# Second feed-forward layer in fp32r parts, softmax in place and both ends of the program rearranged, in a vision-tower kernel

**Profiler page.** The page is one execution under the profiler, slowest core; times in us unless marked ns, Lnnn a source line. Parts: engine busy times, 40 slices in busy tenths (PEclk is TensorE's granted clock), DMA queues, the critical chain, the costliest instruction groups (busy, mean ns, idle before and its releaser), DMA issues.

```text
span 451.5 us, 12210 instructions
## 1 busy us (share of the span) xinstructions
PE 406.3 (90%) x4968; PEld 373.0 (83%) x4968; DVE 243.0 (54%) x645; ACT 206.3 (46%) x416; POOL 91.2 (20%) x122
## 2 busy tenths in 40 slices
PE   2995878887999999999999999999999999779967
PEld 2995766776899989998999899989998999658856
DVE  0124235676474947495749464947494746763220
ACT  0022434553557354735483548354835483345321
POOL 3005303131122212220222022202220221211000
PEclk9999797996999999999999999999999999958969
DMA  7996035425244414441444044405440444200000
GB/s 242 383 313 234 0 91 132 104 72 145 48 123 96 96 29 119 102 102 26 117 101 108 22 121 97 113 22 122 98 109 22 99 99 107 63 13 1 26 0 23
DMA packets 43688, 44.47 MB, mean 98 GB/s; under 512 B 27008, under 2 KB 35728, under 8 KB 43632
## 3 DMA queue, kind: packets, MB, share of 16 engines
q1 hardware_dynamic: 42144, 42.72, 36.2%
q10 hardware_dynamic: 1456, 0.95, 0.8%
q0 software_dynamic: 32, 0.02, 0.1%
HBM read 20.11 MB, written 15.23 MB: 78 GB/s over the span
## 4 chain that ended last, share of the span: by engine, by line
PE 77%; DVE 7%; ACT 6%; DMA 4%; issue 3%; SPq 1%; ACTq 0%; POOL 0%; POOLq 0%; DVEq 0%
PE post_ps L826 11%; PE post_ps L812 9%; PE pre_ps L692 9%; PE pre_ps L678 9%; PE post_ps L785 9%; PE ot_ps L764 7%; PE s_ps L734 5%; PE pt_ps L746 4%; PE pre_ps L711 4%; PE pre_ps L709 3%; ACT qr_sb L889 2%; PE pre_ps L635 2%; DMA arena_r<-in_pix 2%; ACT q_sb L891 2%; PE post_ps L635 1%
## 5 line engine op out<-in xcount | busy, mean ns | idle before, releaser
L576 POOL TENSOR_TENSOR arena_p<-arena_p,precip 85x340 f32<-85x340 f32 x64 | 48.0, 751 | 235.3 <-DVE precip L1124 235.3
L919 ACT ACTIVATE arena_p<-shifted 85x340 f32<-85x340 f32 x64 | 30.3, 484 | 76.9 <-DVE shifted L1113 76.8
L1122 DVE TENSOR_REDUCE psums<-arena_p 85x4 f32<-85x340 f32 x64 | 31.3, 490 | 46.4 <-ACT arena_p L919 46.4
L785 PE MATMUL post_ps<-w_o,arena_o 128*114 128x192 f32 (+1 forms) x288 | 51.9, 336 | 0.8 <-ACT arena_o L937 0.8
L826 PE MATMUL post_ps<-w_out,hid 128*114 128x192 f32 (+1 forms) x288 | 51.2, 330 | 1.5 <-ACT hid L949 1.5
L785 PEld LDWEIGHTS post_ps<-w_o,arena_o 128*114 128x114 f32 (+1 forms) x288 | 47.8, 184 | 1.0 <-issue 1.0
L826 PEld LDWEIGHTS post_ps<-w_out,hid 128*114 128x114 f32 (+1 forms) x288 | 45.8, 178 | 2.5 <-ACT hid L949 2.0
L764 PE MATMUL ot_ps<-arena_p,arena_v 85*32 85x85 f32 x1536 | 36.2, 243 | 8.6 <-ACT arena_p L928 5.9
L764 PEld LDWEIGHTS ot_ps<-arena_p,arena_v 85*32 85x32 f32 x1536 | 29.8, 112 | 15.5 <-issue 9.6
L928 ACT COPY arena_p<-pt_ps 85x340 f32<-85x340 f32 x64 | 28.0, 437 | 30.8 <-PE pt_ps L746 30.2
L709 PE MATMUL pre_ps<-p_sb,qr_sb 64*64 64x127 f32 x512 | 36.1, 280 | 4.0 <-DVE x_lo L1074 1.4
(11 more groups left out here) (110 smaller groups left out, 845.6 us busy)
## 6 DMA issues: line engine op xcount, KB each, us to landing
r_scratch<-arena_r SPq DMA_DIRECT2D x64, 127.0 KB
arena_r<-r_scratch SPq DMA_DIRECT2D x32, 212.5 KB
arena_v<-v_tiles SPq DMA_DIRECT2D x16, 240.0 KB
arena_v<-in_w SPq DMA_DIRECT2D x4, 576.0 KB, 11.1
arena_v<-v_tiles SPq DMA_DIRECT2D x16, 144.0 KB
arena_r<-in_pix SPq DMA_DIRECT2D x2, 768.0 KB, 7.8
r_scratch<-arena_r SPq DMA_DIRECT2D x32, 43.7 KB
out_h<-y_sb SPq DMA_DIRECT2D x16, 85.5 KB
```

The source lines that it names most:

```text
L576: nc.gpsimd.tensor_tensor(probn[:, buf], prob[:, buf], precip[:, buf].unsqueeze(2).to_broadcast([T, HH, T]), ALU.mult).then_inc(probn_done, 1)
L785: last = nc.tensor.matmul(bank[0:rows, 0:D], ot_sb[:, c, t0:t0 + rows], w_o[:, c, :], start=(c == 0), stop=(c == OC - 1))
```

**Starting point.**

- time, median of 3 runs: 452.54 us (452.34 to 452.86)
- profiled execution: time, span: 453.28 us, 451.5 us
- TensorE busy: 406.3 us (90%), 4968 instructions
- VectorE busy: 243.0 us (54%)
- ScalarE busy: 206.3 us (46%)
- GpSimd busy: 91.2 us (20%)
- chain that ended last: TensorE 77%, VectorE 7%, ScalarE 6%, DMA 4%, issue 3%
- mean granted TensorE clock: 0.955

**Reference program.**

```python
h = tokens(images)                                # (32, 85, 192), three patch sizes + cls
h = h + attn(layernorm(h))                        # softmax(content + rel) @ v @ Wo + bo
h = h + gelu(layernorm(h) @ in_weight.T + in_bias) @ out_weight     # 192 -> 768 -> 192
```

**Modification.**

- down: GELU's output goes to a raw buffer (3 in turn). VectorE rounds it to fp32r (hid_hi), GpSimd makes the remainder (hid_lo). w_out is held as rounded part and remainder side by side, 384 columns. A tile's sum is hid_hi times both parts (384 columns) plus hid_lo times the rounded part (192 columns); VectorE adds both halves.
- softmax: the shifted scores stay in st_sb and the normalized probabilities in prob; two buffers are gone.
- banks: the four dense PSUM banks are one pool, dealt out by a table: one ring of four in the prologue, in quad 0 and in the tail, two rings of two between.
- start: dummy products on zeros ahead of the first tiles and before the third; the loads of the value and feed-forward weights are issued later; roundings, splits and the first norm are placed elsewhere among the prologue's work.
- end: in the last quad the feed-forward part is planned one slot earlier, and its own second norm and feed-forward part go in two parts (two tiles, one tile).

```diff
-        w_out = sb("w_out", [128, MH, D])
+        w_out = sb("w_out", [128, MH, 2 * D], F32R)
 ...
-PRE_AT = pre_sequence()
-TAIL_WO = {0: 0, 1: 1}
+BANKS = 4
+PRE_BANKS, POST_BANKS = (0, 1), (2, 3)
+def tile_parts(q):
+    return [(0, len(TILES))] if q < NQ - 1 else [(0, len(TILES) - 1), (len(TILES) - 1, len(TILES))]
 ...
 PLAN_FIRST = {
-    (1, 2): [("qk", 4)],
-    (2, 0): [("qk", 5), ("qk", 6)],
-    (3, 0): [("qk", 7)],
+    (2, 0): [("qk", 4), ("qk", 5)],
+    (3, 0): [("qk", 6), ("qk", 7)],
 ...
 PLAN_LAST = {
-    (5, 0): [("x2t", 0)],
-    (6, 0): [("up", 0), ("up", 1)],
-    (6, 1): [("up", 2), ("up", 3)],
-    (6, 2): [("up", 4), ("up", 5)],
-    (7, 0): [("down", 0)],
-    (7, 1): [("down", 1)],
-    (7, 2): [("down", 2)],
+    (4, 0): [("x2t", 0)],
+    (5, 0): [("up", 0), ("up", 1)],
+    (5, 1): [("up", 2), ("up", 3)],
+    (5, 2): [("up", 4), ("up", 5)],
+    (6, 0): [("down", 0)],
+    (7, 0): [("down", 1)],
 }
-GELU_AT = {q: 5 for q in range(1, NQ - 1)} | {NQ - 1: 6}
+LAST_WO = (7, 1)
+TAIL = [("down", NQ - 2, 2), ("wo", NQ - 1, 1), ("wo", NQ - 1, 2), ("x2t", NQ - 1, 0)]
+TAIL += [("up", NQ - 1, m) for m in range(MH)]
+TAIL += [("down", NQ - 1, 0), ("x2t", NQ - 1, 1)]
+TAIL += [("up", NQ - 1, MH + m) for m in range(MH)]
+TAIL += [("down", NQ - 1, 1), ("down", NQ - 1, 2)]
+GELU_AT = {q: 5 for q in range(1, NQ)}
 ...
 def probs_ahead(q, slot):
-    return slot % 2 == 0 and slot != GELU_AT.get(q, HALVES) + 1
+    return slot % 2 == 0 and not edge(q)              # edge: q in (0, NQ - 1)
 ...
+def bank_table():
+    table, used, turn = {}, [0] * BANKS, {}
+    for q, item in product_order():
+        if q in (None, 0):
+            ring = tuple(range(BANKS))
+        elif q == NQ:
+            ring = POST_BANKS + PRE_BANKS
+        else:
+            ring = PRE_BANKS if item[0] in ("xt", "qk", "v", "rel") else POST_BANKS
+        for use in bank_uses(*item):
+            bank = ring[turn.get(ring, 0) % len(ring)]
 ...
         # sync engine
-            load_weights("v", WV, WIN)
 ...
-            load_weights("in", WIN, WCOLS)
-            (b_in, w_o, w_out)
             for i in range(REST, len(TOK_TILES)): ...          # store the token tiles
+            sp.wait_ge(h_ld[0], 16 * len(TILES))
+            load_weights("v", WV, WIN)
+            sp.wait_ge(tok_mm, len(TOK_TILES))
+            load_weights("in", WIN, WCOLS)
+            (b_in, w_o, w_out)
 ...
         # GpSimd
+            def up(q, par, n):
+                part, m = divmod(n, MH)
+                cols = columns(*tile_parts(q)[part])
+                pool.wait_ge(hid_hi_done, (q + part) * MH + m + 1)
+                if m == 0 and part == 0 and q > 0:
+                    filled(pool, "down", q - 1, len(TILES) - 1)
+                nc.gpsimd.tensor_tensor(hid_lo[:, m, cols], hid_raw[m % GELU_RING][:, cols],
+                                        hid_hi[:, m, cols].bitcast(F32), ALU.subtract).then_inc(hid_split, 1)
 ...
         # TensorE
+            def keep_streaming(products):
+                for _ in range(products):
+                    nc.tensor.matmul(pt_ps[:, :], idle_data[:, 0:128], idle_data[:, 128:640], start=True, stop=True)
+            pe.wait_ge(idle_set, 1)
+            keep_streaming(3)
             for i, (kind, t) in enumerate(TOK_TILES):
+                if i == 2:
+                    keep_streaming(2)
 ...
             def down(q, par, j):
                 for m in range(MH):
-                    last = nc.tensor.matmul(bank[0:rows, 0:D], hid[:, m, t0:t0 + rows], w_out[:, m, :],
+                    if j == tile_parts(q)[part][0]:
+                        pe.wait_ge(hid_split, (q + part) * MH + m + 1)
+                    if m > 0:
+                        nc.tensor.matmul(bank[0:rows, 0:D], hid_lo[:, m, t0:t0 + rows], w_out[:, m, 0:D],
+                                         start=False, stop=False)
+                    last = nc.tensor.matmul(bank[0:rows, 0:2 * D], hid_hi[:, m, t0:t0 + rows], w_out[:, m, :],
                                             start=(m == 0), stop=(m == MH - 1))
+                    if m == 0:
+                        nc.tensor.matmul(bank[0:rows, 0:D], hid_lo[:, m, t0:t0 + rows], w_out[:, m, 0:D],
+                                         start=False, stop=False)
 ...
             def iteration(q, par):
                 for slot in range(HALVES):
-                    weighted_values(lagged(q, par, slot, LAG_VALUES))
+                    if not edge(q):
+                        weighted_values(lagged(q, par, slot, LAG_VALUES))
                     ...rel
                     content(lagged(q, par, slot, 0))
+                    if edge(q):
+                        weighted_values(lagged(q, par, slot, LAG_VALUES))
 ...
         # ScalarE
             def exponentials(where):
-                wait(act, probn_done, a - RING + 1)
-                nc.scalar.activation(prob[:, ring(where)], shifted[:, half],
+                wait(act, pt_full, a - RING + 1)
+                nc.scalar.activation(prob[:, ring(where)], st_sb[:, half],
 ...
             def up(q, par, n):
-                nc.scalar.activation(hid[:, m, :], post_ps[n % 2][:, 0:NT], ACT.Gelu,
+                wait(act, hid_split, (q + part) * MH + m - GELU_RING + 1)
+                nc.scalar.activation(hid_raw[m % GELU_RING][:, cols], ps[:, cols], ACT.Gelu,
 ...
         # VectorE
             def scores_add(where):
-                    wait(dve, shifted_done[half], n)
+                    wait(dve, exp_done, 2 * (n - 1) + half + 1)
 ...
+            def up(q, par, n):
+                evacuated(dve, "up", q, n)
+                nc.vector.tensor_copy(hid_hi[:, m, cols], hid_raw[m % GELU_RING][:, cols]).then_inc(hid_hi_done, 1)
             def down(q, par, j):
-                nc.vector.tensor_tensor(y_sb[0:rows, j, :], post_ps[n % 2][0:rows, 0:D], h1[0:rows, j, :],
-                                        ALU.add).then_inc(post_evac[n % 2], 1)
+                nc.vector.tensor_tensor(y_sb[0:rows, j, :], ps[0:rows, 0:D], h1[0:rows, j, :],
+                                        ALU.add).then_inc(y_half, 1)
+                dve.wait_ge(y_half, q * len(TILES) + j + 1)
+                nc.vector.tensor_tensor(y_sb[0:rows, j, :], y_sb[0:rows, j, :], ps[0:rows, D:2 * D],
+                                        ALU.add).then_inc(free, 1)
```

More of the change, by code:

```diff
@@ L169, in planned, with edge @@
     plan = PLAN_FIRST if q == 0 else PLAN_LAST if q == NQ - 1 else PLAN
-    return [(kind, q + QUAD_OF[kind], n) for kind, n in plan.get((slot, part), ()) if q + QUAD_OF[kind] < NQ]
+    items = [(kind, q + QUAD_OF[kind], n) for kind, n in plan.get((slot, part), ()) if q + QUAD_OF[kind] < NQ]
+    if q == NQ - 1 and (slot, part) == LAST_WO:
+        items.append(("wo", q, 0))
+    return items
+def edge(q):
+    return q in (0, NQ - 1)
 def probs_ahead(q, slot):
-    return slot % 2 == 0 and slot != GELU_AT.get(q, HALVES) + 1
+    return slot % 2 == 0 and not edge(q)
 def rel_image(q, slot):
@@ L199, in pre_sequence @@
             if where is not None:
[L200 removed]
+                yield q, ("rel", *where)
             for part in range(3):
                 for item in planned(q, slot, part):
[L203 to L210 removed]
+                    yield q, item
+    for item in TAIL:
+        yield NQ, item
+def bank_table():
[9 more added lines that the diff above has]
+            bank = ring[turn.get(ring, 0) % len(ring)]
+            turn[ring] = turn.get(ring, 0) + 1
+            used[bank] += 1
+            table[use] = bank, used[bank]
+    return table
+BANK_OF = bank_table()
 def positional_windows():
@@ L377, in build, with w_a_raw @@
         block = ctx.enter_context(nc.Block())
+        def w_a_raw(c0, c1):
+            return arena_o[:, c0:c1] if c1 <= WIN else w_in_raw[:, c0 - WIN:c1 - WIN]
         def w_b_raw(c0, c1):
@@ L387, in wait, with evacuated, filled @@
             eng.wait_ge(s, value)
[L389 to L395, removed]
+        def evacuated(eng, kind, q, n, part=0):
+            bank, count = BANK_OF[(kind, q, n, part)]
+            eng.wait_ge(work_evac[bank], count)
+        def filled(eng, kind, q, n, part=0):
+            bank, count = BANK_OF[(kind, q, n, part)]
+            eng.wait_ge(work_full[bank], count)
+            return work_ps[bank], work_evac[bank]
         def lagged(q, par, slot, lag):
@@ L469, in move_values @@
                         for half in range(2):
-                            bank, count = pre_at(("v", q, j, half))
-                            sp.wait_ge(pre_evac[bank], count)
+                            evacuated(sp, "v", q, j, half)
                     sp.dma_start(v_sb[tokens, par, img].rearrange("p h v -> p (h v)"),
@@ L478, in skew @@
                 for half in range(2):
-                    bank, count = pre_at(("rel", q, img, half))
-                    sp.wait_ge(pre_evac[bank], count)
+                    evacuated(sp, "rel", q, img, half)
```

(132 more changed lines are left out.)

283 lines of the change are left out of this document (142 added, 141 removed).

**Forecast.** The prediction took TensorE to bound the kernel in the steady middle. From 452.5 us it took 10 us for the second feed-forward layer and 10 us for the ends, giving 432.5 us, stated as 433 us, in 423 to 455 us.

**Outcome.** New time over old: 0.9897, so faster.

The kernel after takes 449.08 us (median of 20 runs, 443.6 to 454.26), the kernel before 452.35 us (20 runs): 3.3 us or 0.7% less. Without the six slow runs of the kernel after, those more than 1.5% above its fastest, the ratio is 0.9897 (95% interval 0.9873 to 0.9922), so 1.0% faster. The profiled execution of the kernel after took 454.26 us, above the median; its lines are read for shapes and distances, and the totals come from the medians.

The account below looks back on a forecast made before the run.

Parts of the forecast that it names:

- The price of the pair of products: Second feed-forward layer: an fp32r pair takes 0.26 to 0.34 us against 0.356 in fp32, saving 2 to 14 us, counted 10.
- The rival: Second feed-forward layer: the 192-column fp32r product takes 0.356 us, the pair 0.53, the kernel 469 us; slower given 0.18.
- What its work shrinks there should come off the end nearly in full: Steady middle: TensorE, busy 39.3 of 40 us, bounds the kernel, so its saved work shortens the total; 10 us counted.
- VectorE is busy 24.7 of 40 us and can take it: Steady middle: VectorE has room for one more addition per tile, about 0.3 us, and six roundings per quad.
- The ends: Start and end of the kernel: of some 20 us lost to half clock and idle TensorE, 10 us come back.

**Why the prediction was right in direction and wrong in size.**

Forecast were 433 us (423 to 455), 19.5 us less than before; measured were 449.1 us against 452.4 before, 3.3 us less. The direction held. The main cause of the small gain: the shorter second layer saves TensorE 0.9 us per quad, but TensorE's work in that stretch did not alone set the length of a quad (the period of the pipeline, 45.3 us before); a chain behind GELU, through ScalarE, GpSimd and VectorE, takes as long, and the change made that chain longer and put TensorE to wait for it. A quad grew to 46.4 us, and to 47.7 us where the clock fell as well. The gain that is left comes from the ends.

**The price of the pair of products: right within its bounds.** The forecast had fp32 at 0.356 us, the fp32r pair at 0.26 to 0.34 us, 2 to 14 us less in all, and counted 10. It took 0.356 us from busy time, in which products overlap; from start to start fp32 takes 0.34 us. The pair takes 0.275 us at full clock, and a whole tile 1.74 us in place of 2.04: 0.30 us x 24 tiles = 7.2 us less TensorE work. The rival, that 192 fp32r columns run no faster than fp32, fell: they take 0.09 us.

**"What its work shrinks there should come off the end nearly in full": this step failed.** It was read from TensorE's busy time, 39.3 of 40 us at full clock. With half of the second layer's products left out of the kernel before, 3.1 us less work in a quad, the quad still took 45.3 us at best, and the kernel 451.4 us against 453.9 in the same series (ratio 0.9948). The time went into waits of 0.6 and 1.7 us in front of TensorE, and the transposes of the next input started 27.73 us after the value projection, as with all the products. Before the change the two paths were in balance: TensorE was busy for 44.7 of 45.3 us, and the chain ended in the same moment. Where the forecast took 10 us off, the five middle quads together grew by 8.9 us in one trace of the change and 11.6 us in another.

**"VectorE is busy 24.7 of 40 us and can take it": this failed as well**, for the same reason: a mean over a stretch, not the place. In the slots behind GELU the order is GELU's last chunk, a table load of 1.28 us, the exponentials, then on VectorE sums, copies, scores, maxima, shift, the additions and the next norm, then the next exponential and ScalarE's copy. The change adds to it at two points: GELU's last chunk waits 0.71 us for one of three raw buffers, which GpSimd frees at 0.9 us a chunk, so the exponentials start 17.38 us after the value projection in place of 16.91, and each tile costs VectorE a second addition. With the order put back, and full clock, that makes a quad of 46.2 us against 45.3. With a fourth buffer and one addition per tile as well it was 45.3 us, and the kernel 438.3 us against 453.9 in the same series (ratio 0.966). How much of it is the buffer's and how much the addition's stays open.

**The order of slot 6 was not seen in the diff.** The rewritten condition moved the transposes ahead of the second layer's first tile. TensorE stood idle for 1.66 us in each middle quad, and in some quads, in one execution all of them, the granted clock fell to half behind the gap, for another 1.35 us. This order alone, in the kernel before, cost 6.3 us (458.7 against 452.4, ratio 1.0131). With the old order put back in the kernel after it took 443.9 us (ratio 0.980), some 5 us better than the change as made. Within a quad most of this is the clock: with the gap filled by idle products every quad kept full clock and took 46.4 us, with the old order 46.2. The totals do not settle the split: with the gap filled the kernel took 447.1 us, and the intervals of the ratios (0.9782 to 0.9907 filled, 0.9755 to 0.9846 with the old order, 0.9873 to 0.9922 as made) overlap from one to the next.

**The ends: right in size, with the cause open.** The forecast counted 10 us back there from idle time and half clock. Up to the same point, the first products of w_o in quad 1, the traces show 122.9 us before and 113.0 after, 9.9 us less. TensorE is busy for 96.5 and 96.6 us of it, so what went is idle time, 26.4 us before and 16.4 after; the mean clock went from 0.92 to 0.94 only. Single traces differ here: kernels with the old start reach that point at 120.2 to 123.5 us, kernels with the new one at 112.2 to 113.8 (110.5 with the fourth buffer, where only one chunk of w_out is split). From the same products in quad 6 to the end it is 101.7 us before and 98.5 to 100.9 after, 0.8 to 3.1 us less; the 98.5 stands at a clock of 0.95, the others at 0.89 to 0.90, so no more than 0.8 us is shown for the new plan of the last quad at a like clock. The forecast named the dummy products among the causes; without them the kernel took 449.6 us, 0.6 us more, and the point in quad 1 came 0.8 us later, so nearly all of the shorter start comes from the rest: later weight loads, the earlier norm, roundings placed elsewhere, four banks. Which of these was not tried apart, and that they add up to the 10 us forecast is partly luck.

The sum as measured, from the trace without the dummy products (span 448.2 us against 451.5 before), which has fewer fallen clocks: 9.1 us less at the start, 8.9 us more in the five quads, 3.1 us less at the end, 3.3 us in all. In the five quads 5 x 0.85 = 4.2 us are the longer chain and 3 x 1.35 = 4.1 us the clock; the rest is the order's own wait, near 0.2 us a quad (46.35 against 46.18 us).

**What to carry to other kernels.**

A busy share near 100% in one engine does not show that it alone sets the time: leave out half of the work in question and see whether the period shrinks, before paying other engines to save it. In a software pipeline, compare where the next stage starts relative to a fixed mark (here 27.73 us in three kernels whose TensorE work differs by up to 3.1 us a quad), for that shows which chain sets it. And read a rewritten condition on the order of work as a change in its own right: what TensorE was told to wait for first cost 6.3 us here, behind a table load.

**What the runs showed of the hardware.**

- An idle time of 1.66 us in a TensorE that was busy otherwise lowered the granted clock behind it, to 0.57 as the mean of the next 4 us, yet not in every quad and not in every execution: 3 of 5 quads in one trace, 5 of 5 in another. With 1.57 us of idle products in front of the wait it stayed full in all five, and so it did with a wait of 1.2 us, in the kernel before with the order alone changed. The kernel after spreads accordingly: its fastest run, 443.6 us, has a mean clock of 0.972, its slowest, 454.3 us, one of 0.942.
- fp32r products have no step between 384 and 192 columns here: 0.18 and 0.09 us from start to start.
- Work taken from TensorE can lower its clock: with half the second layer left out, two of five quads took 46.9 us in place of 45.3, at a mean clock of 0.96 in place of 1.00, so less work made the middle 3.0 us longer (229.98 against 226.95 us for five quads).
